# Causal mask without matrix products: added in the row maxima's operation, applied to the probabilities by a minimum with a table

### Which function is being tuned?

```python
x = layernorm(h)                              # (B=2, L=1024, C=128)
q, k, v = split((x @ W_in + b_in).reshape(B, L, 8, 192))
attn = einsum('bihd,bjhd->bijh', q, k) * 64 ** -0.5
mask = tril(ones((L, L)))
attn = attn * mask - 1e9 * (1 - mask)
attn = softmax(attn, axis=2)                  # over the keys j
res  = einsum('bijh,bjhd->bihd', attn, v)
h = h + res.reshape(B, L, 512) @ W_out + b_out + x
```

### What does the change do?

The tables in bf16 and the mask products go. VectorE's maxima of a diagonal tile are now one operation that adds a row table (0 or a large negative number) to the scores in place and takes the negated maximum. The second form of the scores stays unmasked; behind the exponential VectorE takes the minimum of the probabilities of a diagonal block and a table (3e38 where a key is kept, 0 where it is not). GpSimd's sums and TensorE's products with the values wait for that as well. The reciprocals of a unit are made in four pieces (behind the maxima of tiles 3, 4, 5 and 6) instead of two (behind those of tiles 3 and 5). The load of the next stage's first weights waits for the last maxima, as the row table lies in one of its buffers.

```diff
+RECS = 4
+KEEP = 3.0e38
...
+    diagonal = [any(i >= 4 * half for half, i, width, at in tile) for tile in s_tiles]
...
+    def kept_until(tile):
+        return tile // ST * sum(diagonal) + sum(diagonal[:tile % ST])
...
             def spread_reciprocals(u):
 
-                sp.wait_ge(rec_ready, 2 * u + 2)
+                sp.wait_ge(rec_ready, RECS * (u + 1))
...
+            sp.wait_ge(rows_used, rows_until(UNITS, 0))
             for i in range(2):
                 sp.wait_ge(w_head_split, 2 * UNITS)
                 load_w1(0, i, i)
...
             def start_sum(u, t, half, width):
 
                 pool.wait_ge(probs_ready, probs_until(u * ST + t + 1))
+                pool.wait_ge(kept, kept_until(u * ST + t + 1))
...
             def add_sum(u, t):
 
                 pool.wait_ge(probs_ready, probs_until(u * ST + t + 1))
+                pool.wait_ge(kept, kept_until(u * ST + t + 1))
...
-                        dve.tensor_reduce(to, sm[x][:, at:at + width], AX.X, ALU.max, negate=True).then_inc(rows_used, 1)
+                        if j // 4 == c:
+                            dve.tensor_tensor_reduce(sm[x][:, at:at + width], sm[x][:, at:at + width], mask_rows[:, HALF - width:], -1.0, KEEP, ALU.add, ALU.min, to).then_inc(rows_used, 1)
+                        else:
+                            dve.tensor_reduce(to, sm[x][:, at:at + width], AX.X, ALU.max, negate=True).then_inc(rows_used, 1)
+
+            def keep_past(u, t):
+
+                dve.wait_ge(probs_ready, probs_until(u * ST + t + 1))
+                ring = probs[(u * ST + t) % P_RING].rearrange("p x (c q) -> p x c q", q=P)
+                if len(s_tiles[t]) == 2:
+                    to = ring[:, :, 0:4:3, :]
+                    dve.tensor_tensor(to, to, keep[:].unsqueeze(1).unsqueeze(1).broadcast_to([P, 2, 2, P]), ALU.min).then_inc(kept, 1)
+                else:
+                    to = ring[:, :, 0, :]
+                    dve.tensor_tensor(to, to, keep[:].unsqueeze(1).broadcast_to([P, 2, P]), ALU.min).then_inc(kept, 1)
...
             def reciprocals(u, k):
...
-                cols = slice(FAST * k, FAST * (k + 1))
+                cols = slice(HALF // RECS * k, HALF // RECS * (k + 1))
...
-            dve.tensor_copy(tables_b[:], tables_f).then_inc(consts_b, 1)
...
                     if u + 1 < UNITS:
                         maxima(u + 1, m)
-                    if u and m in (3, 5):
-                        reciprocals(u - 1, m // 5)
+                    if diagonal[m] and m < ST - 1:
+                        keep_past(u, m)
+                    if u and 3 <= m < 3 + RECS:
+                        reciprocals(u - 1, m - 3)
                 if u + 1 < UNITS:
                     join_maxima(u + 1)
                     max_rows(u + 1)
+                keep_past(u, ST - 1)
...
-                        mm = pe.matmul(sm[x][:, at:at + cols], q_hi[u % 2][heads[x], P * j:P * (j + 1)], k_hi[u % 2][heads[x], HALF * c:HALF * c + cols], start=True, stop=not on_diag)
-                    if on_diag:
-                        for r in range(2):
-                            first = at + width - P + DK * r
-                            for x in range(2):
-                                mm = pe.matmul(sm[x][:, first:first + DK], ahead[r][heads[x], :], ident_b[heads[x], :], start=False, stop=r == 1)
+                        mm = pe.matmul(sm[x][:, at:at + cols], q_hi[u % 2][heads[x], P * j:P * (j + 1)], k_hi[u % 2][heads[x], HALF * c:HALF * c + cols], start=True, stop=True)
...
-                        mm = pe.matmul(to[x][:, at - before:at + width], ones_r[heads[x], :], max_row[heads[x], queries], start=False, stop=not on_diag)
-                    if on_diag:
-                        for r in range(2):
-                            for x in range(2):
-                                mm = pe.matmul(to[x][:, at + DK * r:at + DK * (r + 1)], behind[r][heads[x], :], ident_b[heads[x], :], start=False, stop=r == 1)
+                        mm = pe.matmul(to[x][:, at - before:at + width], ones_r[heads[x], :], max_row[heads[x], queries], start=False, stop=True)
...
             def weigh(u, t):
 
                 tile = u * ST + t
                 pe.wait_ge(probs_ready, probs_until(tile + 1))
+                pe.wait_ge(kept, kept_until(tile + 1))
```

More of the change, by code:

```diff
@@ L174, in tower @@
         b_v = part(16896, 4, P)
-        tables_f = part(17408, 4 * P + DK)
         ids_i = part(14016, B * L, rows=slice(VOCAB_AT, SEL_K)).bitcast(I32)
@@ L189, in tower @@
         b_out = sb("b_out", [P, D])
[L190 to L193, removed]
+        keep = sb("keep", [P, P])
         y = part(0, 6, B, D)
@@ L230, in tower @@
         w_v_hi, w_v_lo = w1_hi[0][:], w1_lo[0][:]
+        mask_rows = w1[1][:]
         w_head, w_head_hi, w_head_lo = w1[0][:, 0:2 * P], w1_hi[1][:, 0:2 * P], w1_lo[1][:, 0:2 * P]
@@ L309, in tower @@
         ln_lo_ready = sem("ln_lo_ready")
-        consts_b = sem("consts_b")
         v_done = sem("v_done")
@@ L325, in tower @@
         probs_ready = sem("probs_ready")
+        kept = sem("kept")
         weighed = sem("weighed")
@@ L465, in _ @@
             sp.dma_start(ident[:], a["ident"]).then_inc(attn_loaded, 16)
-            sp.dma_start(tables_f, a["mask_tables"]).then_inc(attn_loaded, 16)
+            sp.dma_start(keep[:], a["keep"]).then_inc(attn_loaded, 16)
+            sp.dma_start(mask_rows, a["mask_rows"]).then_inc(attn_loaded, 16)
             sp.dma_start(diag8[:], a["diag8"]).then_inc(attn_loaded, 16)
@@ L617, in split_heads @@
                 pool.tensor_tensor(w_head_lo, w_head, w_head_hi, ALU.subtract).then_inc(w_head_split, 1)
-            pool.wait_ge(attn_loaded, 8 * 16)
+            pool.wait_ge(attn_loaded, 9 * 16)
             pool.tensor_copy(w_v_hi, w_v).then_inc(w_v_split, 1)
@@ L787, in copy_sums @@
                 if u:
-                    act.wait_ge(rec_ready, 2 * u)
+                    act.wait_ge(rec_ready, RECS * u)
                 act.copy(den, pv[0][:]).then_inc(den_copied, 1)
             features_down(0, 0)
-            act.wait_ge(attn_loaded, 8 * 16)
+            act.wait_ge(attn_loaded, 9 * 16)
             for c in range(2):
@@ L982, in reciprocals @@
                     dve.wait_ge(rec_spread, u * 8 * 16)
-                cols = slice(FAST * k, FAST * (k + 1))
+                cols = slice(HALF // RECS * k, HALF // RECS * (k + 1))
                 dve.reciprocal(rec[:, cols], den[:, cols]).then_inc(rec_ready, 1)
             dve.wait_ge(pool_const, POOL_CONSTS)
-            dve.wait_ge(attn_loaded, 8 * 16)
+            dve.wait_ge(attn_loaded, 9 * 16)
             for c in range(2):
@@ L1013, in _ @@
                         low_parts(u + 2, c)
-            for k in range(2):
+            for k in range(RECS):
                 reciprocals(UNITS - 1, k)
@@ L1268, in turn_rows @@
                     mm.then_inc(turned, 1)
-            pe.wait_ge(attn_loaded, 8 * 16)
+            pe.wait_ge(attn_loaded, 9 * 16)
             for k in range(4):
@@ L1316, in score_rows @@
                 for j, c, width, at in m_tiles[m]:
-                    on_diag, cols = j // 4 == c, max(width, FAST)
+                    cols = max(width, FAST)
                     for x in range(2):
-                        mm = pe.matmul(sm[x][:, at:at + cols], q_hi[u % 2][heads[x], P * j:P * (j + 1)], k_hi[u % 2][heads[x], HALF * c:HALF * c + cols], start=True, stop=not on_diag)
-                    if on_diag:
-                        for r in range(2):
-                            first = at + width - P + DK * r
-                            for x in range(2):
-                                mm = pe.matmul(sm[x][:, first:first + DK], ahead[r][heads[x], :], ident_b[heads[x], :], start=False, stop=r == 1)
+                        mm = pe.matmul(sm[x][:, at:at + cols], q_hi[u % 2][heads[x], P * j:P * (j + 1)], k_hi[u % 2][heads[x], HALF * c:HALF * c + cols], start=True, stop=True)
                 mm.then_inc(rows_done, 1)
@@ L1345, in scores @@
                 for half, i, width, at in s_tiles[t]:
-                    before, on_diag, end = max(FAST - width, 0), i >= 4 * half, HALF * (half + 1)
+                    before, end = max(FAST - width, 0), HALF * (half + 1)
                     keys, queries = slice(P * i, P * (i + 1)), slice(end - width - before, end)
@@ L1426, in _ @@
             pe.wait_ge(pool_const, POOL_CONSTS)
-            pe.wait_ge(consts_b, 1)
             for c in range(2):
@@ L1752, in mask_tables @@
 def mask_tables():
-    mask = np.triu(np.full((P, P), NEG, np.float32), 1)
-    twice = lambda v: np.concatenate([v, v])
-    return np.concatenate([twice(mask[0:DK]), twice(mask[DK:P]), twice(mask.T[0:DK]), twice(mask.T[DK:P]), twice(np.eye(DK, dtype=np.float32))], 1)
+    keep = np.triu(np.full((P, P), KEEP, np.float32))
+    rows = np.concatenate([np.zeros((P, HALF - P), np.float32), np.triu(np.full((P, P), NEG, np.float32), 1)], 1)
+    return keep, rows
 def slot_tables():
@@ L1792, in constants @@
```

(2 more changed lines are left out.)

### What did one profiled run look like?

The page is one execution under the profiler, slowest core; times in us unless marked ns, Lnnn a source line. Parts: engine busy times, 40 slices in busy tenths (PEclk is TensorE's granted clock), DMA queues, the critical chain, the costliest instruction groups (busy, mean ns, idle before and its releaser), DMA issues.

```text
span 636.0 us, 11052 instructions
## 1 busy us (share of the span) xinstructions
PE 542.2 (85%) x4160; PEld 407.2 (64%) x4160; DVE 300.8 (47%) x785; ACT 236.9 (37%) x461; POOL 292.6 (46%) x227
## 2 busy tenths in 40 slices
PE   3687799989898989997677899999999759997991
PEld 1564455545565555553366578888887738897991
DVE  1646446766676767662055572222222787241112
ACT  3244234444444444544200344444441135433330
POOL 3460047575859595666823121111583112047771
PEclk9979579999999999997987989999999869999997
DMA  6300000001010101011121001111112300074984
GB/s 166 114 10 8 1 1 10 18 18 30 14 43 9 35 1 35 1 35 25 43 72 28 1 1 34 34 34 33 34 19 37 99 1 2 0 216 137 250 268 115
DMA packets 41504, 32.28 MB, mean 51 GB/s; under 512 B 9897, under 2 KB 33969, under 8 KB 41410
## 3 DMA queue, kind: packets, MB, share of 16 engines
q1 hardware_dynamic: 38420, 28.10, 16.0%
q0 software_dynamic: 1984, 3.05, 2.2%
q10 hardware_dynamic: 1056, 0.52, 0.3%
HBM read 24.36 MB, written 3.16 MB: 43 GB/s over the span
## 4 chain that ended last, share of the span: by engine, by line
PE 55%; POOL 19%; DVE 11%; issue 7%; DMA 4%; ACT 3%; SPq 1%; POOLq 0%; ACTq 0%; DVEq 0%
POOL base L648 11%; PE bank L1505 10%; PE bank L1254 6%; PE bank L1256 4%; PE bank L1255 4%; PE bank L1375 3%; PE bank L1319 3%; PE bank L1676 3%; PE bank L1668 3%; POOL base L641 2%; POOL arena L656 2%; PE bank L1350 2%; PE bank L1647 2%; PE bank L1387 2%; DVE max_part L963 2%
## 5 line engine op out<-in xcount | busy, mean ns | idle before, releaser
L777 ACT ACTIVATE arena<-bank 128x512 f32<-128x512 f32 (+1 forms) x192 | 80.5, 492 | 91.0 <-PE bank L1360 54.2
L648 POOL TENSOR_TENSOR base<-base,arena 128x512 f32<-128x512 f32 (+1 forms) x64 | 103.8, 1621 | 15.1 <-ACT arena L777 8.7
L963 DVE TENSOR_REDUCE max_part<-bank 128x1 f32<-128x512 f32 (+3 forms) x128 | 68.0, 578 | 44.8 <-PE bank L1319 28.7
L1505 PE MATMUL bank<-w,arena 128*128 128x128 f32 (+1 forms) x576 | 76.3, 276 | 0.6 <-ACT arena L839 0.6
L839 ACT ACTIVATE arena<-bank,b 128x512 f32<-128x512 f32 (+2 forms) x96 | 51.6, 546 | 64.2 <-PE bank L1256 63.9
L1505 PEld LDWEIGHTS bank<-w,arena 128*128 128x128 f32 (+1 forms) x576 | 68.6, 179 | 7.3 <-issue 2.2
L1375 PE MATMUL bank<-arena 128*64 128x512 f32 (+3 forms) x384 | 72.5, 500 | 0.0
L1134 DVE SCALAR_TENSOR_TENSOR arena<-bank,wsel_f,arena 128x128 f32<-128x128 f32 (+1 forms) x72 | 25.1, 349 | 88.0 <-PE bank L1505 87.6
L1319 PE MATMUL bank<-arena_r 64*128 64x512 f32 (+2 forms) x192 | 42.7, 455 | 9.9 <-DVE max_part L963 5.3
L608 POOL TENSOR_TENSOR rstd<-var_eps,minus_half 128x8 f32<-128x8 f32 x9 | 15.0, 1663 | 75.8 <-DVE var_eps L924 75.8
L1319 PEld LDWEIGHTS bank<-arena_r 64*128 64x128 f32 x192 | 19.1, 196 | 39.2 <-DVE max_part L963 25.5
(11 more groups left out here) (224 smaller groups left out, 1113.8 us busy)
## 6 DMA issues: line engine op xcount, KB each, us to landing
arena<-in_w_g SPq DMA_DIRECT2D x34, 256.0 KB, 4.5
ln<-w SPq DMA_DIRECT2D x64, 64.0 KB, 2.0
w<-in_w_f SPq DMA_DIRECT2D x16, 256.0 KB, 2.9
w<-in_w_g SPq DMA_DIRECT2D x12, 256.0 KB, 3.6
w<-in_w_qk SPq DMA_DIRECT2D x8, 128.0 KB, 2.0
inverse<-in_inverse SPq DMA_DIRECT2D x1, 896.0 KB
fwd_pair<-in_fwd_pair SPq DMA_DIRECT2D x1, 768.0 KB
ln_rows<-ln SPq DMA_DIRECT2D x2, 256.0 KB, 3.0
```

The lines of the kernel that those rows point to most:

```text
L648: pool.tensor_tensor(acc[:, :, half, HALF - width:], acc[:, :, half, HALF - width:], probs[(u * ST + t) % P_RING][:, :, at:at + width], AL ...
L777: act.activation(probs[tile % P_RING][:, x, at:at + width], st[2 * (t % 2) + x][:, at:at + width], ACT.Exp, scale=DK ** -0.5).then_inc(pro ...
L963: dve.tensor_reduce(to, sm[x][:, at:at + width], AX.X, ALU.max, negate=True).then_inc(rows_used, 1)
L1505: mm = pe.matmul(bank[2 + k % RING[layer]][0:rows, 0:D], hid[:, c, P * t:P * t + rows], w2[i][:, c, :], start=(c == 0), stop=(c == FC - 1))
```

### How long did it take before?

| what | before |
|---|---|
| median of 3 runs | 637.27 us (634.95 to 637.66) |
| profiled execution | 637.99 us, its span 636.0 us |
| mean granted TensorE clock | 0.931 |
| TensorE busy | 542.2 us (85%) |
| VectorE busy | 300.8 us (47%) |
| GpSimd busy | 292.6 us (46%) |
| ScalarE busy | 236.9 us (37%) |
| stage from 185 to 210 us | TensorE 23.00, GpSimd 17.93, VectorE 16.23, ScalarE 11.44 us of 25 |

### Faster or slower?

Change in run time: +2.9%.

The changed kernel takes 654.19 us (median of 4, 652.3 to 655.73) beside 636.11 us for the kernel before: ratio 1.0294, 95% interval 1.0245 to 1.0344. It is 18 us slower.

A forecast was written before the change was run, and what follows sets the result against it. The prediction took the attention loop between column sums, 29.56 us a period, as the bound: 1.5 us more in six units, +9 us, less 2.5 us elsewhere, +6.5 us, gives 643.5 us, 8 times in 10 between 633 and 652 us.

The forecast's parts named there:

- What bounds the stage is a loop from column sums over reciprocals, transfers and GpSimd to the next column sums: Middle attention stage: consecutive column sums start 29.56 us apart, a loop through VectorE's reciprocals, eight transfers and GpSimd.
- Mask products cost little: Attention loop: a group of four mask products holds TensorE for 0.07 us; five groups in the loop, 0.35 us.
- The transfers leave 1.5 us later, and the period grows by that: Attention loop: added VectorE work sends transfers 1.7 us later, less 0.2 us TensorE gains: 1.5 us per period.
- Six units have it: +9 us: Attention stage: the added 1.5 us per period falls in six units, +9 us.
- What the change saves elsewhere gives back 2.5 us: Opening, first and last units: fewer products there, and a dropped table conversion, give back 2.5 us.
- A clamp takes 0.6 us: VectorE, ahead of the maxima that began at 177.10: the third tile's clamp, 512 elements, an estimated 0.6 us.
- The way to the other side: Attention loop: earlier rows and idle gaps absorb added work; 2 us less in six units, kernel 633 us; chance faster 0.2.

### Why was the prediction right in direction and wrong in size?

The main cause: in four pieces, the last reciprocals of a unit stand behind one more pair of maxima in VectorE's queue. The transfers of the reciprocals, and with them GpSimd's normalisation and TensorE's next column sums (the products that give the denominators), come later; TensorE then waits longer in every round, falls to its lower clock, and the round grows once more. The kernel before with nothing but these four later pieces takes 653.96 us, ratio 1.0289, and the whole change 654.19, ratio 1.0294. With four pieces in the two old places the kernel before takes 636.04 us, ratio 1.002, and the changed kernel with two pieces in the old places 642.47 us, ratio 1.0121: about 11 of its 18 us are gone.

The loop in three stretches, us:

| kernel, unit by the start of its column sums | sums to transfers | transfers to normalisation | normalisation to next sums | period |
|---|---|---|---|---|
| before, 173.00 | 11.61 | 6.46 | 11.49 | 29.56 |
| changed, first unit, sums at the full clock | 12.47 | 6.51 | 12.03 | 31.01 |
| changed, 173.75, lower clock | 14.72 | 6.45 | 12.02 | 33.19 |
| before with four later pieces, 177.08, lower clock | 14.35 | 6.45 | 11.47 | 32.27 |
| before with four pieces in the old places, 172.70 | 11.63 | 6.46 | 11.49 | 29.58 |
| changed with two pieces, 172.51 | 11.98 | 6.47 | 11.84 | 30.29 |

- "What bounds the stage is a loop from column sums over reciprocals, transfers and GpSimd to the next column sums": right. In the profiled executions of the five slower variants, the seven rounds between the first and the last column sums grew as well, by 9.4 to 18.1 us, and by 19.5 us in the changed kernel.
- "Mask products cost little": right in that the stage's speed did not follow from TensorE's work: it has 512 instructions fewer and waits longer. But the 0.07 us that a group of four held TensorE was too low a price. With four later pieces, the transfers leave 12.85 us behind the sums with the mask products and 12.09 us without them (the changed kernel without the minimum on the probabilities, both in the first unit at the full clock): 0.76 us a round, masked maxima included, where the prediction reckoned a gain of 0.2 us less 0.4 for the maxima.
- "The transfers leave 1.5 us later, and the period grows by that": right at the full clock, as a sum. The changed kernel's stretches with the clock up, 12.47 + 6.46 + 12.02 us, make 30.95 us, 1.4 more than 29.56. The parts were not those named: the transfers leave 0.86 us later, and 0.53 us come on GpSimd's side, which the prediction left alone. That the sum came out was in part luck. Of the 0.86 us, the later places make 0.49 (12.47 against 11.98 us with two pieces).
- "Six units have it: +9 us": here the size failed. The prediction held TensorE's clock at the level of the kernel before. Behind waits of 3.4 to 5.6 us the granted clock is 0.50 in the next four microseconds (0.59 in one round), the column sums take 1.93 instead of 1.06 us, and the transfers leave 14.4 us behind them (mean of the second to the sixth round) instead of 12.47: 1.9 us in each of five rounds, 9.6 us. One round of the kernel before had the lower clock as well and lost 1.6 us by it, so 8.0 us are new. These six rounds grew by 17.9 us where 9 were reckoned: 8.0 by the lower clock, 5.1 by the transfers' later start at the full clock, 2.4 on GpSimd, and 2.4 because transfers landed late. The seventh round adds 1.6 us. The Trainium skill, "TensorE: Matmul & The Clock Gate", section "HAM oscillation — how this bites in real kernels", tells of a loop in which a wait in each round, there for a DMA, makes each round start at the lower clock. This trace agrees: the column sums ran at 1.2 GHz in every round but the first.
- "What the change saves elsewhere gives back 2.5 us": about right, as far as single executions show it. The first column sums start 2.4 us earlier (111.87 to 109.43), and the part behind the last is 0.6 us shorter. But with two pieces, which changes nothing ahead of them, the changed kernel starts them at 110.89, so 1.5 us lie within what single executions differ by.
- "A clamp takes 0.6 us": near when GpSimd is idle (0.69 us), wrong otherwise (up to 2.84 us; see the last section). A clamp is the minimum that masks the probabilities. The clamps cost about 6 us: without them the changed kernel takes 647.84 us.
- The way to the other side, that TensorE's earlier rows and VectorE's gaps take up the added work, came about in part only. With two pieces VectorE waits 0.60 us for TensorE ahead of the sixth tile's maxima in the first round, and with four pieces that wait is gone. The later places cost 0.49 us there, less than the 1.29 us of a pair of maxima. There was no more slack to take up: in the later round that starts at 173.75, VectorE works without a gap from 180.02 us to the end of the last reciprocal at 188.44.

The parts do not add up. The later places cost 18.5 us in the kernel before and about 11 us on top of the rest of the change; the rest costs 7.0 us by itself. One reason that the traces show is that a round either has the lower clock or not: with two pieces it came in one of the first six rounds, and with four later pieces, with or without the clamps, in five.

That the clock lies on the path is seen in the traces. In all eight, among the first six rounds, those with a granted clock of 1.00 in the four microseconds from the sums on have the same stretch from the sums to the transfers to within 0.03 us in a kernel; in those with 0.50 to 0.64 it is 1.3 to 3.0 us longer. With the wait filled by products that nobody reads, the transfers of the kernel with the four later pieces left 12.85 us behind the sums again in five rounds of six, and from the first column sums to the last it took 215.10 instead of 223.29 us in the profiled execution. That execution, 646.30 us, lies 4.9 us below the median of its kernel, and the unfilled one, 655.18 us, 1.2 us above its own. The medians, 651.16 and 653.96 us, do not show the gain clearly, though the mean granted clock rose in all four (0.928 to 0.935 against 0.909 to 0.915). So what the lower clock costs in a round is shown; how much of it the whole kernel gets back when the wait is filled, and how dependably, is open.

### What carries over to other kernels?

When several engines hand work round in a loop, cost a change by the loop: the place of an instruction in an in-order queue, ahead of what the loop waits for, counts more than its length. Splitting an operation to let other work in between delays its end by that work, less the waits that it fills: 1.23 us in the kernel before, 0.49 us in the changed one. A busy share of 47% on that engine says nothing against it. And ask whether the added wait lets TensorE's clock fall, for then the loop grows a second time: after waits of 0.8 us the column sums of the kernel before ran at 2.4 GHz, and after waits of 3.4 us and more the changed kernel ran them at 1.2 GHz in every round. After waits of 1.2 to 1.5 us the traces show both.

### What did the runs show of the hardware?

A VectorE operation with both inputs in SBUF and GpSimd's additions hold each other up. The timeline of the changed kernel shows the clamps (the minimum on the probabilities) of 256 and 512 elements against GpSimd's additions, and alone:

```profile
168.47 1.29 DVE L984 TENSOR_TENSOR arena<-arena,keep 128x256 f32<-128x256 f32 x1
...
189.40 0.42 DVE L984 TENSOR_TENSOR arena<-arena,keep 128x256 f32<-128x256 f32 x1
...
195.83 2.06 DVE L981 TENSOR_TENSOR arena<-arena,keep 128x512 f32<-128x512 f32 x1
...
197.29 2.84 POOL L655 TENSOR_TENSOR base<-base,arena 128x1024 f32<-128x1024 f32 x1
200.30 2.38 POOL L655 TENSOR_TENSOR base<-base,arena 128x1024 f32<-128x1024 f32 x1 [0.17 <-POOL base L655]
```

At 189.40 GpSimd waits for the transfers and the clamp takes 0.42 us; at 168.47 GpSimd is adding and it takes 1.29. The addition that starts at 197.29, while a clamp is still running, takes 2.84 us, the next 2.38. In the changed kernel without clamps GpSimd's way from the normalisation to the next column sums takes 11.4 to 11.5 us, with them mostly 12.0. The Trainium skill, "SBUF — State Buffer", section "SBUF: two separate sides", says that a VectorE operation with two SBUF inputs and a GpSimd operation that reads SBUF share a pair of ports, which one of them holds for its whole length; the trace agrees.

The masked maxima are two records each, 0.70 us for 512 elements and 0.14 us for reading the accumulator, which overlap in part: a pair of them took 1.40 us (176.45 to 177.85), a pair of plain maxima 1.29. Adding the mask in the maxima's operation cost 0.11 us a pair.

Transfers of the reciprocals landed late where a packet of another queue fell among them. Two units of the changed kernel with two pieces, and the queues of the transfers that took longer (packets, MB, share of 16 engines):

```profile
184.49 4.94 SPq L502 DMA_DIRECT2D ln<-w  x8
...
214.78 6.56 SPq L502 DMA_DIRECT2D ln<-w  x8
```
```profile
q1 hardware_dynamic: 384, 0.52, 26.5%
q8 instruction: 1, 0.02, 1.3%
q14 instruction: 1, 0.01, 0.3%
```

The eight traces have 64 units. In 24 of them a packet of queue 8 (of the kind instruction) starts 0.3 to 5.4 us behind the first of the eight issues, and the last transfer lands 6.8 to 8.0 us behind it. In two it starts later, at 6.0 and 6.3 us, and landing takes 6.4 us. In the 38 without one it takes 6.4 to 6.5 us in 35 and 6.7 to 6.9 us in three. The kernel before has no such packet among the transfers of its first six units, the changed kernel in three of them, and with two pieces it has them in three as well. Where these packets fall in the loop is not something the change set out to do, and why they would hold the transfers up is not shown. The smaller packets of queue 14 fall among transfers that land in 6.4 us as well.
